# One score block of the next head, placed ahead of the output projection in long rows

### Which function is being tuned?

```python
q = rms_norm((x @ Wq).reshape(Bx, Sx, H, D), gq)        # H = 16, D = 128
k = rms_norm((x @ Wk).reshape(Bx, Sx, KV, D), gk)       # KV = 4
v = (x @ Wv).reshape(Bx, Sx, KV, D)
k = jnp.repeat(k, n_rep, axis=2)
v = jnp.repeat(v, n_rep, axis=2)
attn = jnp.einsum('bqhd,bkhd->bhqk', q, k) * scale
attn = jnp.where(causal, attn, -jnp.inf)
attn = jax.nn.softmax(attn, axis=-1)
out = jnp.einsum('bhqk,bkhd->bqhd', attn, v).reshape(Bx, Sx, H * D)
return out @ Wo
...
x = x + _L0_attn_ref(_layernorm(x, axis=-1), ...)
x = x + _L0_ffn_ref(_layernorm(x, axis=-1), ...)
```

### What was edited?

In head 0 of a row that has its projection at a tile j >= 1 of that head (rows 8 to 15), the first score block of head 1 is put directly ahead of the projection, on TensorE and VectorE. It is then left out where head 1's scores were. On ScalarE, the end of a head now flushes the exponentials of that head alone, so that the block made ahead keeps its place with its own head's.

```diff
@@ group_steps
         sums_head = 1 if i == 0 else 0
+        ahead = []
         for h in range(GH):
             scores = [("score", i, h, b) for b in range(len(score_blocks(i)))] if i < NT else []
             tiles = quarter(i, h)
-            steps += scores
+            steps += [s for s in scores if s not in ahead]
...
             for j in tiles:
                 steps.append(("pT", i - 1, j))
                 if j >= 1 and projections:
+                    if h == 0 and i < NT:
+                        ahead.append(("score", i, 1, 0))
+                        steps += ahead
                     steps.append(("wo", projections.pop()))
@@ scalar_steps
         if step[0] == "score":
             exps.append(step)
-        elif step[0] in ("q", "end"):
+        elif step[0] == "end":
+            out += [e for e in exps if e[:3] == ("score",) + step[1:]] + [step]
+            exps = [e for e in exps if e[:3] != ("score",) + step[1:]]
+        elif step[0] == "q":
             out += exps + [step]
             exps = []
```

### What did one profiled run look like?

The page is one execution under the profiler, slowest core; times in us unless marked ns, Lnnn a source line. Parts: engine busy times, 40 slices in busy tenths (PEclk is TensorE's granted clock), DMA queues, the critical chain, the costliest instruction groups (busy, mean ns, idle before and its releaser), DMA issues.

```text
span 1517.4 us, 28460 instructions
## 1 busy us (share of the span) xinstructions
PE 1446.4 (95%) x8516; PEld 1212.3 (80%) x8516; DVE 1099.7 (72%) x2740; ACT 976.5 (64%) x2350; POOL 502.3 (33%) x624
## 2 busy tenths in 40 slices
PE   5999999999899999999899999999999999998998
PEld 5788878878688888878788888878788888877886
DVE  6787777776677777776677777776787777777555
ACT  5576667666576667766566766766566666665443
POOL 3543333322543332322443332322543332420000
PEclk9999999999999999999999999999999999999999
DMA  4000000000000000000000000000000000001000
GB/s 115 15 2 1 1 2 1 1 1 23 16 2 1 1 2 1 1 1 22 17 2 1 1 2 1 1 1 1 21 1 1 1 1 1 1 1 39 6 23 28
DMA packets 13598, 13.64 MB, mean 9 GB/s; under 512 B 2432, under 2 KB 12160, under 8 KB 13440
## 3 DMA queue, kind: packets, MB, share of 16 engines
q1 hardware_dynamic: 11536, 11.60, 2.5%
q10 hardware_dynamic: 1904, 0.14, 0.1%
HBM read 9.64 MB, written 2.10 MB: 8 GB/s over the span
## 4 chain that ended last, share of the span: by engine, by line
PE 86%; DVE 6%; ACT 4%; issue 2%; POOL 1%; DMA 0%; ACTq 0%; DVEq 0%; POOLq 0%; SPq 0%
PE slot L885 38%; PE outT L885 23%; PE tslot L958 15%; PE tslot L885 8%; DVE outT_lo L803 2%; ACT outT_hi L637 1%; PE slot L887 1%; ACT probs_odd L624 1%; ACT pT_hi L632 1%; DVE block_max L774 1%; PE tslot L937 1%; DVE bn L728 1%; DVE pT_lo L798 0%; DMA x<-in_L_attn_x_dram 0%; DVE probs_even L735 0%
## 5 line engine op out<-in xcount | busy, mean ns | idle before, releaser
L798 DVE TENSOR_TENSOR pT_lo<-tslot,pT_hi 128x512 fp32r<-128x512 f32 x544 | 374.4, 689 | 195.6 <-ACT pT_hi L632 192.5
L632 ACT ACTIVATE pT_hi<-tslot 128x512 fp32r<-128x512 f32 x544 | 326.2, 600 | 214.0 <-PE tslot L958 213.7
L774 DVE TENSOR_REDUCE block_max<-slot 128x1 f32<-128x512 f32 (+3 forms) x640 | 365.0, 603 | 56.1 <-PE slot L885 52.8
L540 POOL TENSOR_SCALAR probs_odd<-probs_odd,row_inv 128x256 f32<-128x256 f32 (+8 forms) x156 | 164.3, 1058 | 378.7 <-DVE row_inv L701 378.6
L540 POOL TENSOR_SCALAR probs_even<-probs_even,row_inv 128x384 f32<-128x384 f32 (+11 forms) x152 | 149.8, 989 | 337.4 <-DVE row_inv L701 337.3
L885 PE MATMUL slot<-kT_hi,qT_lo 128*128 128x512 f32 (+2 forms) x640 | 255.7, 400 | 0.0
L885 PE MATMUL outT<-pT_hi,v_hi 128*128 128x512 f32 x544 | 250.5, 460 | 2.1 <-DVE pT_lo L798 2.1
L885 PE MATMUL slot<-kT_hi,qT_hi 128*128 128x512 f32 (+2 forms) x640 | 241.0, 377 | 9.5 <-ACT probs_even L624 4.8
L624 ACT ACTIVATE probs_odd<-slot,bias,q_scale 128x512 f32<-128x512 f32 (+1 forms) x320 | 236.8, 742 | 15.1 <-DVE scaled_max L787 14.6
L624 ACT ACTIVATE probs_even<-slot,bias,q_scale 128x512 f32<-128x512 f32 (+2 forms) x320 | 222.1, 699 | 26.1 <-DVE scaled_max L787 25.0
L885 PE MATMUL slot<-kT_lo,qT_hi 128*128 128x512 f32 (+2 forms) x640 | 234.7, 367 | 0.0
(11 more groups left out here) (117 smaller groups left out, 2498.7 us busy)
## 6 DMA issues: line engine op xcount, KB each, us to landing
x<-in_L_attn_x_dram SPq DMA_DIRECT2D x4, 512.0 KB, 7.1
w_raw<-in_L_attn_Wq_dram SPq DMA_DIRECT2D x4, 512.0 KB, 4.0
w_raw<-in_L_attn_Wo_dram SPq DMA_DIRECT2D x4, 512.0 KB, 3.8
out_dram<-x SPq DMA_DIRECT2D x16, 128.0 KB, 1.7
w_raw<-in_L_ffn_down_w_dram SPq DMA_DIRECT2D x1, 704.0 KB, 4.1
probs_even<-in_L_ffn_gate_w_dram SPq DMA_DIRECT2D x1, 640.0 KB, 4.4
probs_even<-in_L_ffn_up_w_dram SPq DMA_DIRECT2D x1, 640.0 KB, 5.6
w_raw<-in_L_attn_Wk_dram SPq DMA_DIRECT2D x4, 128.0 KB, 2.2
```

The source lines that it names most:

```text
L540: nc.gpsimd.tensor_scalar(row, row, row_inv[:, i % 2, h:h + 1], 1.0, ALU.mult, ALU.mult).then_inc(probs_ready, 1)
L632: nc.scalar.activation(pT_hi[:, n % PBUFS, :], bank[:, :], ACT.Copy).then_inc(t_hi, 1)
L774: nc.vector.tensor_reduce(block_max[:, a, h, b:b + 1], bank[:, 0:blocks[b][1]], AX.X, ALU.max).then_inc(max_done, 1)
L798: nc.vector.tensor_tensor(pT_lo[:, n % PBUFS, :], bank[:, :], pT_hi[:, n % PBUFS, :].bitcast(fp32), ALU.subtract).then_inc(t_free, 1)
```

### How long did it take before?

| | |
|---|---|
| time, median of 3 runs | 1518.4 us (1517.19 to 1522.93) |
| span of the profiled execution | 1517.4 us |
| TensorE matmul (PE) busy | 1446.4 us, 95% |
| TensorE weight load (PEld) busy | 1212.3 us, 80% |
| VectorE (DVE) busy | 1099.7 us, 72% |
| ScalarE (ACT) busy | 976.5 us, 64% |
| GpSimd (POOL) busy | 502.3 us, 33% |
| chain that ended last: PE / DVE / ACT | 86% / 6% / 4% |
| granted TensorE clock, each of 40 slices | 9 tenths or more of full speed |

### What did the forecast say?

The prediction took TensorE, busy 95% of the span, to bound the kernel. Its terms, -9.6 + 11 = about +1.5 us on 1518.4, gave 1520 us, 8 times in 10 between 1511 and 1529.

### Faster or slower?

Change in run time: +0.22%.

| | before | changed |
|---|---|---|
| median of 20 runs, us | 1519.38 (1517.19 to 1524.01) | 1523.39 (1519.41 to 1524.63) |
| span of the profiled execution, us | 1517.4 | 1519.5 |

The ratio is 1.0022, with a 95% interval from 1.0016 to 1.0028: a small loss, within half a per cent, and clear of the noise. The ratio stands for 3.3 us; the medians are 4.0 us apart, which the interval (2.4 to 4.3 us) takes in.

What follows compares the result with a forecast made beforehand.

Steps and rivals of the forecast that it cites:

- two halves of the long rows: Rows 8 to 11 gain 9.6 us and rows 12 to 15 lose 9 to 13 us, netting about +1.5 us.
- TensorE bounds the kernel: Whole kernel: TensorE is busy 95% of the span, and changes on its own chain count in full.
- the gain in the three-block rows: Rows 8 to 11: the ahead block takes the free fourth bank and fills the gap, 0.6 us sixteen times, -9.6 us.
- in the four-block rows TensorE would wait 1.1 us: Rows 12 to 15: waiting for head 0's first bank replaces the 0.54 us projection wait, 0.56 us worse, sixteen times.
- a later block of head 1 would then find its bank not yet free: Rows 12 to 15: head 1's third block, one place sooner, waits for its bank, up to 0.25 us more.
- The strongest way to the other side: Long rows: the bank is back in time, all 32 gaps close, 1500 us; faster by over 0.5% given 0.10.

### Why was the prediction right, and where its sizes were off?

The forecast was 1520 us, a draw in which two halves of the long rows nearly cancel. Measured was 1523.4 us against 1519.4 (the forecast started from 1518.4, the median of three runs). The main cause of the outcome is that cancellation, with the losing half the larger: with the block ahead in rows 8 to 11 alone the kernel took 1509.6 us against 1519.9 (-10.3), with it in rows 12 to 15 alone 1533.6 us (+13.7). What tells the halves apart is the number of score banks. There are four; three blocks a head leave one free for the next head's block, four leave none.

- That TensorE bounds the kernel and every gap in it counts in full: right. TensorE's busy time is 1446.5 us with the change and 1446.4 without, and in rows 8 to 11 each row but one became shorter by the full length of the block.
- That the gain in the three-block rows is 16 x 0.6 = 9.6 us: the mechanism was right, the size slightly low. It is 10.3 us, 0.65 to 0.70 us in 15 rows. Row 10 of the last group gained 0.42 us: its transposes started late, and TensorE had no wait for outT_lo to fill there. In the rows that had one, the projection starts 1.58 us after the transposes with the block and without it, so the gain is the block's whole 0.69 us, and not the 0.54 us of idle time that the profile writes beside the projection plus something for the restart.
- That in the four-block rows TensorE would wait 1.1 us for the exponential of head 0's first block in place of 0.54 us for the projection's input: right. The wait is 1.09 us in the twelve such rows of the first three groups and 1.01 to 1.06 in the last group. The forecast's size had some luck: its own rows give 998.89 - 997.85 = 1.04 us, so 0.50 us worse, and it rounded to 1.1 and 0.56; it left out that the matmul starts 0.05 us after the bank is free (in row 15 of the changed kernel 999.22 against 999.17). The price is 9.0 us of the 13.7 by the times and 8.3 by the sums of rows, where 9.0 were forecast: with the block behind the projection, where that bank is long free, the kernel took only 4.7 us more than before. And with the exponential moved ahead of a copy on ScalarE and TensorE's order untouched, the wait fell from 1.09 to 0.57 us and the loss in these rows from 13.6 to 5.9 us.
- That a later block of head 1 would then find its bank not yet free, for up to 0.25 us: the step was right and the term mis-sized, 4.7 us by the times and 5.3 by the sums of rows, against 4 at most. In the third group it is 0.23 to 0.34 us in rows 12 to 14 and 0.56 us in row 15. Two things were missing. First, in row 15 the bank comes back 0.93 us after the first score matmul that stands in head 1's own place, before and after alike (1002.00 - 1001.07 and 1003.52 - 1002.59), which is the 0.24 us that was forecast; but the block starts 0.06 us after that (1003.58), the matmul behind it follows 0.33 us later (1003.91) and not 0.23, and the fourth block, whose bank is late as well, takes 0.07 us more up to the next transposes (0.88 us against 0.81). Second, the forecast read this term from row 15 alone. In rows 12 to 14 it is another bank, the fourth, that comes late. Row 13 of the changed kernel's timeline shows it:

```profile
942.94 0.60 ACT L624 ACTIVATE qT_hi<-tslot 128x512 fp32r<-128x512 f32 x1
...
943.24 0.39 PE L892 MATMUL slot<-kT_hi,qT_hi 128*128 128x512 f32 x1
...
943.87 0.21 ACT L631 ACTIVATION_READ_ACCUMULATOR probs_odd<-slot,bias,q_scale 128x1 f32 x1
...
944.14 0.39 PE L892 MATMUL slot<-kT_hi,qT_hi 128*128 128x256 f32 x1
```

  The exponential that frees the bank stands behind the copy of the transposed q and ends at 943.87 + 0.21 = 944.08 us; the block was due at 943.24 + 0.70 = 943.94 and starts at 944.14. The size of this loss was measured, with the block behind the projection; that the late bank causes it is read from such times, and from the waits of weight loads for a bank in that run (20 in rows 12 to 15, against 4 before); it was not tested by moving the exponential.
- The sum: +9 to +13 us were forecast for rows 12 to 15, measured were +13.7; -9.6 for rows 8 to 11, measured -10.3. The net came out at +3.4 in place of +1.5 us; the two sizes that were too small, 0.7 us of gain and some 2.7 of loss, partly cancel, so the closeness of the total says less than the halves do.
- The strongest way to the other side, all 32 gaps of the long rows closing for 1500 us, needed the bank to be back in time in the four-block rows too. It wasn't; only the gaps of rows 8 to 11 closed at no price, 15 of them (34 waits for outT_lo before, 19 with the block ahead in these rows alone). The long rows had 31 such gaps, not 32; the other three of the 34 stand between groups.

On the weights, the Trainium skill, page "TensorE: Matmul & The Clock Gate", section "Architectural detail: the array is 16× 32×32, not 1× 128×128", says that TensorE's queue can pull a weight load ahead of matmuls still in flight. The trace agrees for matmuls that wait for nothing (a start every 0.23 us, with loads of 0.19 us hidden behind them: in the kernel before, the load for the matmul of 1001.30 us starts at 1001.07, when the matmul ahead of it starts). Behind a wait for a bank it shows no such lead. In row 13 of the changed kernel's timeline the block ahead of the projection shows it: TensorE's matmul and its weight load start together, and the next matmul comes 0.34 us later, at 939.08:

```profile
938.74 0.19 PEld L892 LDWEIGHTS slot<-kT_hi,qT_hi 128*128 128x128 f32 x1 [1.33 <-ACT probs_odd L631]
938.74 0.50 PE L892 MATMUL slot<-kT_hi,qT_hi 128*128 128x512 f32 x1 [1.09 <-ACT probs_odd L631]
```

### What carries over to other kernels?

Work pulled forward to fill a gap must have its output buffer free by then: count the buffers in the ring that it takes one of, and find in the trace when the last reader of that buffer ends, for every shape of the loop and not for one. Where the shapes differ (here three or four blocks on four banks), apply the change only where the count leaves a buffer over: that alone was worth 10.3 us here, and the same move in the other rows cost 13.7. And taking one item out of its old place removes slack there too; look at who wanted the next buffers one item later. Look at the waits of the weight loads and the starts of the matmuls for that: here delays of 0.1 to 0.3 us at a bank, which cost 4.7 us in all, did not show in the waits of the matmuls.

### What did the runs show of the hardware that was not expected?

TensorE's granted clock falls for a few microseconds where one group passes into the next, and not always equally. Windows of 3 us around the first such passage, in the kernel before (busy us and instructions of each engine, then the granted clock):

```profile
core 0: us, PE busy (x) PEld busy (x) DVE busy (x) ACT busy (x) POOL busy (x), PEclk, DMA share, GB/s
...
379.00:382.00 3.00, 0.93 (x6) 0.69 (x6) 0.98 (x2) 0.00 (x0) 0.00 (x0) 1.00 0.02 5
382.00:385.00 3.00, 3.00 (x15) 2.32 (x13) 0.51 (x3) 0.60 (x1) 0.75 (x1) 0.62 0.03 8
...
391.00:394.00 3.00, 1.48 (x9) 0.85 (x8) 2.63 (x11) 1.61 (x5) 2.25 (x4) 1.00 0.29 72
394.00:397.00 3.00, 2.34 (x19) 1.87 (x18) 2.01 (x14) 2.24 (x7) 1.68 (x3) 1.00 0.33 111
```

and in the kernel that makes the exponential ahead of a copy on ScalarE (the block ahead in rows 12 to 15 alone):

```profile
381.00:384.00 3.00, 0.59 (x5) 0.39 (x4) 1.12 (x3) 0.00 (x0) 0.00 (x0) 0.96 0.05 11
384.00:387.00 3.00, 2.97 (x8) 2.18 (x9) 0.00 (x0) 0.01 (x1) 0.00 (x0) 0.50 0.04 8
...
393.00:396.00 3.00, 1.89 (x10) 1.14 (x8) 2.63 (x10) 1.31 (x4) 2.52 (x5) 1.00 0.16 28
396.00:399.00 3.00, 2.03 (x12) 1.52 (x12) 2.43 (x11) 1.81 (x6) 1.27 (x4) 0.74 0.49 155
399.00:402.00 3.00, 3.00 (x12) 2.66 (x12) 2.13 (x9) 2.53 (x8) 2.79 (x5) 0.50 0.00 0
402.00:405.00 3.00, 3.00 (x12) 2.38 (x11) 2.66 (x8) 1.53 (x3) 1.33 (x5) 0.62 0.00 0
```

In both, TensorE had done under 1 us of work in the 3 us before the first drop (0.93 and 0.59 us, at the end of a loop pass). The next 3 us had a granted clock of 0.62 and 0.50 of full speed; 0.50 is the lower of its two levels, 1.2 GHz, and 0.62 a mean of both. The kernel with the exponential first had a second drop 12 us later, over three stretches (0.74, 0.50 and 0.62), with 1.89 us of work in the stretch ahead of it and 2.03 in its first; the kernel before had 1.48 and 2.34 us of work in the stretches at that place and kept the full clock. From the last outT_hi copy of the first group to the first of the second, the kernel before took 22.72 us (376.38 to 399.10), the changed kernel 23.60 and the kernel with the exponential first 24.62. The order of the work in this passage is the same in all three kernels, so 1 to 2 us a passage come and go with something else, and the lower clock goes with them. It differs within one execution too: in the kernel before, the second passage had both drops (a granted clock of 0.50 in the stretch from 724.36 us, 0.73 and 0.71 in the two from 736.36) and took 23.54 us. Nor did the first drop always follow: with the block behind the projection TensorE did 0.67 us of work in the 3 us from 379.18, the four stretches behind them kept the full clock, and the clock fell (to 0.53) only in the stretch from 394.18. What decides between these cases was not tried. The times follow the clock: of the five executions of the kernel with the exponential first, the two with a mean granted clock of 0.983 took 1530.9 and 1531.0 us, the two with 0.989 and 0.990 took 1526.0 and 1524.7. For the same reason the rows' own sums are steadier here than the times, whose intervals reach 2 to 3 us to either side in the runs of the experiments.
